# Ring banks filled ahead, alternating slots, and four buffers instead of two in a two-layer graph network kernel

## The chip, the cores and the metric

The kernel runs on one core of one Trainium2 chip. The metric is the device time of one execution in microseconds (us), from the first to the last instruction and what lies around them; the median of the runs is compared. Five engines work side by side, each through its own list of instructions in order: TensorE (PE, matrix products), VectorE (DVE), ScalarE (ACT), GpSimd (POOL) and SyncE (SP, which here issues most of the transfers). They wait for each other by semaphores.

## The reference, cut to what matters

Two layers of a graph network over 50,000 nodes with 160 features (64 scalars and 32 vectors of three components) and 25,000 edges. After each layer the input is added and a layer norm is taken.

```
edge_index = stack([src, dst])
# layer 0: message per edge, summed per node, then a tensor product of the node with its sum
m0, m1 = _tp(xj0, xj1, e0, e1, wm000, wm011, wm101, wm110);  d0, d1 = _lin(xj0, xj1, lm0, lm1)
agg = segment_sum(_merge(m0 + d0, m1 + d1), row);            a0, a1 = _split(agg)
u0, u1 = _tp(x0, x1, a0, a1, wu000, wu011, wu101, wu110);    ud0, ud1 = _lin(x0, x1, lu0, lu1)
layer0 = x + _merge(u0 + ud0, u1 + ud1)
x = layernorm(x + layer0)
# layer 1: gated convolution over the edges
x = layernorm(x + layer1(x, edge_attr_3, edge_attr_64, weights, edge_index))
# _tp, with y1 and x1 of three components:
out0 = einsum('eu,ev,uvw->ew', x0, y0, w000) + INV_SQRT3 * einsum('euk,evk,uvw->ew', x1, y1, w110)
out1 = einsum('eu,evk,uvw->ewk', x0, y1, w011) + einsum('euk,ev,uvw->ewk', x1, y0, w101)
```

The second `_tp` of layer 0, 64 x 64 x 64 and its relatives, is the bulk of the arithmetic. It is linear in the messages, so the kernel takes it per edge and sums afterwards.

## The kernel before

The program has four stages, one after the other: `layer0_edges`, `nodes_middle` (the linear part on all nodes and the first layer norm), `layer1_edges`, and `nodes_last` (skip weights, gate and the second layer norm).

**layer0_edges** goes over the edges in NB = 50 blocks of 500 edges (T = 4 tiles of P = 125). A block is a fixed list of 36 slots, `SLOTS`, four times a pattern of nine. A slot is one of three kinds, and each is a chain PE, DVE, PE:

- "z": PE fills both halves of a PSUM ring bank with partial products (`fill`, line 672), DVE multiplies each half by three components (`multiply`, line 774, two instructions) into `pz`, POOL adds them (`z_sums`, line 527, three instructions), and PE contracts each of the three sums into `acc1` (`contract`, line 701, "sel" units k = 0, 1, 2). `pz` has two buffers.
- "x0": SP loads a replicated row pair `sx0` from memory, DVE multiplies it by `a0P` (line 791), PE contracts the two halves into `acc0` (line 693, two "w" units). Four buffers.
- "x1": PE fills a ring bank (line 680), DVE multiplies (line 791), PE contracts two "w" units (line 693). Three buffers.

The ring has two banks, used in turn by the z and x1 slots (`RING_SLOTS`). Units go to 64 columns of the PE array each, alternating between the two halves (`COLUMN`).

PE's own order is written out by `main` of the tensor block: at slot j it issues the fill of slot j, then sums of the block before (`SUM_AT`), then preparation jobs of the block after (`PREP_AT`), then the units whose time `_at` in `UNITS` is j. All sums and jobs go through one PSUM bank, `small`: PE writes it, ACT copies it out (lines 942, 945, 980), and only then may PE write the next. There are 16 jobs and 4 sums in a block. ACT goes through the slots in its own order; at slot 3 it waits for the gathered rows of the next block (`part_0`), at slot 4 it copies the first sum. DVE has two subtractions for the jobs (`input_low`, at `LOW_AT`).

```
    _at = _base + {1: 3, 2: 5, 3: 5, 5: 7, 6: 8, 7: 10, 8: 10}.get(_p, 0)
...
SUM_AT = [4, 5, 6, 7]
PREP_AT = [9, 13, 14, 15, 17, 18, 19, 20, 21, 22, 27, 28, 29, 30, 31, 32]
```

**nodes_middle** and **nodes_last** go over the nodes in 100 iterations of 500. In `nodes_middle` PE turns the rows and applies the weights, DVE adds (y, line 1320) and takes the moments (lines 1324 and 1327), ACT takes the deviation (line 1286), DVE the reciprocal and offset (lines 1332 and 1334), and ACT writes three of four normalized tiles (line 1293), DVE the fourth. DVE's `moments` of iteration b+1 comes before its `normed` of b, and waits until the tiles of b-1 are written, since y has two buffers. `nodes_last` is alike: DVE adds the skip part (line 1993), z (line 2000), the moments, and the offset (line 2011); POOL makes the gated f (lines 1969 and 1970) and the power (line 1960); ACT writes four tiles (line 1931). z has two buffers. SP loads eight iterations ahead and stores the result, two iterations to a transfer.

Of the kernel before, what the change touches and what calls it, by code (L numbers as in the profile page):

```python
# [133 lines left out]
def layer0_edges(nc, tools, x, x0_d, upd, agg, upd_r, agg_r, src_v, dst_v, ea4_v, ea3_v, srcT, unitT, N, NB, RN,  # L134
# [204 lines left out]
    def _(sp):  # L339
# [40 lines left out]
        def main(b, q, more=True, more2=True, zeros={}):  # L380
# [3 lines left out]
            for s in range(NX0):  # L384
# [10 lines left out]
                if more and s == 5:  # L395
                    x0_store(b + 1, 1 - q)
# [364 lines left out]
    def _(dve):  # L761
# [6 lines left out]
        def multiply(b, q, j):  # L768
            if SLOTS[j][0] == "z":
                of = ring[RING_SLOTS.index(j) % 2]  # L770
# [397 lines left out]
def nodes_middle(nc, tools, x_v, upd_v, x1_v, NBN, ident, identb, w_lin):  # L1168
# [957 lines left out]
```

## Time and profile before

| | |
|---|---|
| median of 3 runs | 5673.74 us (5672.8 to 5678.09) |
| the profiled execution: its own time, its span | 5684.19 us, 5682.3 us |
| granted TensorE clock, mean | 0.972 |
| busy PE, DVE, POOL, ACT | 87%, 73%, 67%, 32% of the span |
| layer 0's edges | from the start to about 3870 us |
| middle nodes | about 3920 to 4330 us |
| layer 1's edges | about 4330 to 5200 us |
| last nodes | about 5200 to 5682 us |

How to read it: the profile is one execution, and a clock of 1.00 is 2.4 GHz, 0.50 is 1.2 GHz. "Idle before" is the time in which an engine did nothing before an instruction, with what ended it. A busy share is a mean over stages with different limits.

### The profile page before, as it was taken

How to read it: one execution, taken by the hardware profiler on the slowest of the kernel's cores; microseconds unless marked ns; L12 is line 12 of the kernel's file. 1: busy time of each engine (PE TensorE's matmuls, PEld its weight loads, DVE VectorE, ACT ScalarE, POOL GpSimd, SP SyncE). 2: the span in 40 equal slices, each digit the busy share in tenths (PEclk: the TensorE clock that was granted, in tenths of full speed). 3: DMA queues.
4: the chain of work that ended last, by engine and by line, in shares of the span. 5: the costliest groups of instructions: out<-in, count | busy, mean ns of one | idle time of the engine just before them, and what ended most of it. 6: DMA issues, size and time to landing. Idle time of an engine off the chain costs nothing. (4 is left out here: it accounts for less than half of the span.)

```text
span 5682.3 us, 93665 instructions
## 1 busy us (share of the span) xinstructions
PE 4926.9 (87%) x23998; PEld 2484.9 (44%) x23998; DVE 4152.1 (73%) x5976; ACT 1830.3 (32%) x4258; POOL 3780.0 (67%) x3465
## 2 busy tenths in 40 slices
PE   2889999999999999999999999996886999996776
PEld 1333333333333333333333333333554766674554
DVE  3777877788788778778877878885665666564777
ACT  1222222222222222222222222222554444443555
POOL 3577777777777777777777777762001888885555
PEclk9999999999999999999999999998998999998999
DMA  5956666666666656666666666666885666665886
GB/s 152 275 130 137 136 134 136 145 140 136 139 141 137 137 138 134 137 143 141 135 138 139 139 136 138 136 139 159 231 231 129 110 102 105 106 104 126 217 218 182
DMA packets 600882, 836.43 MB, mean 147 GB/s; under 512 B 233378, under 2 KB 525930, under 8 KB 600808
## 3 DMA queue, kind: packets, MB, share of 16 engines
q1 hardware_dynamic: 378920, 748.25, 53.0%
q0 software_dynamic: 214400, 84.80, 10.9%
q10 hardware_dynamic: 7488, 2.51, 0.2%
q8 instruction: 32, 0.52, 0.0%
q14 instruction: 42, 0.34, 0.0%
HBM read 656.26 MB, written 177.06 MB: 147 GB/s over the span
## 5 line engine op out<-in xcount | busy, mean ns | idle before, releaser
L527 POOL TENSOR_TENSOR pz<-pz 128x500 f32<-128x500 f32 x1200 | 1467.7, 1256 | 676.4 <-DVE pz L774 633.3
L693 PE MATMUL acc<-px,w_dir 128*64 128x500 f32 x5600 | 1587.6, 618 | 20.1 <-DVE px L791 20.1
L791 DVE TENSOR_TENSOR px<-ring,a1T 128x1000 f32<-128x1000 f32 x600 | 718.8, 1199 | 552.0 <-PE ring L680 541.4
L791 DVE TENSOR_TENSOR px<-sx,a0P 128x1000 f32<-128x1000 f32 x800 | 917.5, 1188 | 17.6 <-DMA sx<-x_rows 17.6
L774 DVE TENSOR_TENSOR pz<-ring,a1T 128x1500 f32<-128x1500 f32 x400 | 687.2, 1718 | 189.7 <-PE ring L672 189.7
L701 PE MATMUL acc<-pz,sel_w 128*64 128x500 f32 x2400 | 796.4, 598 | 5.7 <-POOL pz L527 5.1
L774 DVE TENSOR_TENSOR pz<-ring,x1T 128x1500 f32<-128x1500 f32 x400 | 684.0, 1710 | 0.0
L680 PE MATMUL ring<-stk,sel_x 96*64 96x500 bf16 x2400 | 659.4, 377 | 0.0
L693 PEld LDWEIGHTS acc<-px,w_dir 128*64 128x64 f32 x5600 | 409.8, 139 | 537.5 <-issue 329.9
L1491 POOL DMA_INDIRECT xg<-x,idst x200 | 256.2, 1281 | 540.2 <-DMA ef<-in_edge_attr_dram 439.6
L516 POOL DMA_INDIRECT upd<-osum,row x200 | 407.5, 2038 | 151.7 <-issue 105.2
L1500 POOL DMA_INDIRECT agg<-osum,row x200 | 410.5, 2052 | 77.7 <-issue 54.5
L701 PEld LDWEIGHTS acc<-pz,sel_w 128*64 128x64 f32 x2400 | 215.1, 142 | 424.9 <-issue 388.4
L680 PEld LDWEIGHTS ring<-stk,sel_x 96*64 96x64 bf16 x2400 | 237.2, 110 | 294.3 <-issue 258.3
L1147 PE MATMUL sbank<-w_skip,nT 128*125 128x192 f32 (+2 forms) x1200 | 228.2, 347 | 99.0 <-ACT nT L1155 99.0
L443 POOL DMA_INDIRECT xs<-in_x_dram,isrc x200 | 249.9, 1249 | 63.0 <-issue 62.7
L672 PE MATMUL ring<-x0hl,w 128*128 128x500 f32 x800 | 289.8, 444 | 0.4 <-PEq L746 0.4
L445 POOL DMA_INDIRECT xd<-in_x_dram,idst x200 | 243.1, 1216 | 60.9 <-DVE px L791 26.8
L942 ACT ACTIVATE a1T<-small 128x500 f32<-128x500 f32 x150 | 88.2, 588 | 566.5 <-PE small L638 566.5
L1147 PE MATMUL ybank<-w_lin,xT 128*125 128x160 f32 (+3 forms) x1200 | 206.4, 328 | 69.0 <-ACT xT L1155 58.9
L672 PEld LDWEIGHTS ring<-x0hl,w 128*128 128x128 f32 x800 | 119.6, 188 | 318.4 <-DVE px L791 179.7
L672 PE MATMUL ring<-a0hl,w 128*128 128x500 f32 x800 | 247.7, 391 | 0.0
(220 smaller groups left out, 7847.9 us busy)
## 6 DMA issues: line engine op xcount, KB each, us to landing
sx<-x_rows SPq DMA_DIRECT2D x1600, 250.0 KB
agg<-zero SPq DMA_DIRECT2D x50, 672.0 KB
al<-agg SPq DMA_DIRECT2D x50, 672.0 KB
shT<-unit_by_tile SPq DMA_DIRECT2D x150, 187.5 KB, 4.1
upd<-zero SPq DMA_DIRECT2D x20, 1400.0 KB
xn<-in_x_dram SPq DMA_DIRECT2D x50, 560.0 KB
un<-upd SPq DMA_DIRECT2D x50, 560.0 KB
x<-x1n SPq DMA_DIRECT2D x50, 560.0 KB
```

The costliest lines, as they stand in the source:

```text
L443: pool.indirect_dma_start(xs[0:P, t, :], None, x, bass.IndirectOffsetOnAxis(ap=isrc[0:P, q, t:t + 1], axis=0)).then_inc(gat[q], 16)
L516: pool.indirect_dma_start(upd, bass.IndirectOffsetOnAxis(ap=row[0:P, q, t:t + 1], axis=0), osum[0:P, t, :], None, compute_op=ALU.add).then ...
L527: pool.tensor_tensor(p[:, k, :], p[:, k, :], p[:, 3 + k, :], ALU.add).then_inc(pool_done, 1)
L672: m = pe.matmul(to[:, i, 0:W], wt[:, part, 4 * g:4 * g + 4, :].rearrange("u w v -> u (w v)"), hl[:, q, :], start=(part == 0), stop=(part = ...
L680: m = pe.matmul(to[64 * h:64 * h + 64, i, 0:W], sel[:, at + 64 * h:at + 64 * h + 64], of, start=True, stop=True)
L693: m = pe.matmul(acc0[at, 0:W], w_dir[:, n, :], (px0 if of == "x0" else px1)[:, i, h, :], start=(u in OPENS), stop=(u in CLOSES))
L701: m = pe.matmul(acc1[at, 0:W], sel_w[:, row:row + M0], pz[:, g % 2, k, :], start=(u in OPENS), stop=(u in CLOSES))
L774: dve.tensor_tensor(p[:, 3 * i:3 * i + 3, :], of[:, i, 0:W].unsqueeze(1).to_broadcast([128, 3, W]), by[:, q, :, :], ALU.mult).then_inc(op_ ...
L791: dve.tensor_tensor(to, of, by, ALU.mult).then_inc(op_done, 1)
L1147: m = pe.matmul(banks[h][0:P, lo:hi], chunks[r0:r1, c, :], w[r0:r1, offsets[n]:offsets[n] + hi - lo], start=(n == 0 or h != APPLY[n - 1][3 ...
L1491: pool.indirect_dma_start(xg[0:P, q, t, :], None, x1, at).then_inc(gat[q], 16)
L1500: pool.indirect_dma_start(agg, bass.IndirectOffsetOnAxis(ap=row[0:P, q, t:t + 1], axis=0), osum[0:P, q, t, :], None, compute_op=ALU.add).t ...
```

## The change

Layer 0. The pattern of nine slots is put in another order, in which no two x0 slots and no two x1 slots are neighbours. `FILL_AT` gives each ring slot the slot at which PE issues its fill: two slots after that of the bank's last user, so up to two slots ahead of its own, within the block. The times of units follow the new order; sums go to slots 4, 6, 8, 10 and the jobs to 12 and 16 to 33. DVE's `multiply` gets explicit waits (`free`) for the buffers of z and x1, which the fill's place had implied. SP stores x0T at its eighth x0 slot instead of the sixth.

Node stages. y, mv, sd, rs and off, and z, mvz, rsz and offz, get four buffers instead of two, and the waits name the iteration four back instead of two.

```
-    SLOTS += [("z", _g), ("x0", 4 * _g), ("x0", 4 * _g + 2), ("x1", (_g, 0), (_g, 1)),
-              ("z", _g + 1), ("x0", 4 * _g + 4), ("x0", 4 * _g + 6), ("x1", (_g, 2), (_g + 1, 2)),
-              ("x1", (_g + 1, 0), (_g + 1, 1))]
+    SLOTS += [("z", _g), ("x0", 4 * _g), ("x1", (_g, 0), (_g, 1)), ("x0", 4 * _g + 2),
+              ("z", _g + 1), ("x1", (_g, 2), (_g + 1, 2)), ("x0", 4 * _g + 4),
+              ("x1", (_g + 1, 0), (_g + 1, 1)), ("x0", 4 * _g + 6)]
...
+FILL_AT = {_j: max(0, min(_j, RING_SLOTS[_n - 2] - (0 if _n >= 2 else NSLOT) + 2)) for _n, _j in enumerate(RING_SLOTS)}
...
-    _at = _base + {1: 3, 2: 5, 3: 5, 5: 7, 6: 8, 7: 10, 8: 10}.get(_p, 0)
+    _at = _base + {1: 3, 2: 4, 3: 5, 5: 7, 6: 8, 7: 9, 8: 10}.get(_p, 0)
...
-SUM_AT = [4, 5, 6, 7]
-PREP_AT = [9, 13, 14, 15, 17, 18, 19, 20, 21, 22, 27, 28, 29, 30, 31, 32]
-LOW_AT = [11, 24]
+SUM_AT = [4, 6, 8, 10]
+PREP_AT = [12, 16, 17, 18, 19, 20, 21, 22, 23, 24, 28, 29, 30, 31, 32, 33]
+LOW_AT = [14, 26]
+
+X0_OUT = 7
...
-                if more and s == 5:
+                if more and s == X0_OUT:
                     x0_store(b + 1, 1 - q)
...
-                if j in RING_SLOTS:
-                    fill(b, q, j)
+                for r in RING_SLOTS:
+                    if FILL_AT[r] == j:
+                        fill(b, q, r)
...
         def multiply(b, q, j):
+            def free(slots, n):
+                at = slots.index(j)
+                last = used(b, LAST_UNIT[slots[at - n]])
+                dve.wait_ge(unit_done, last if at >= n else last - NU)
+
             if SLOTS[j][0] == "z":
+                free(Z_SLOT, 2)
...
-                last = used(b, LAST_UNIT[X0_SLOTS[s - RX0]])
-                dve.wait_ge(unit_done, last if s >= RX0 else last - NU)
+                free(X0_SLOTS, RX0)
...
             else:
+                free(X1_SLOTS, RX1)
...
-    y = sb("y", [128, 2, T, D])
+    y = sb("y", [128, 4, T, D])
...
         def deviation(b, q):
             act.wait_ge(stats, b * 8 + 8)
-            if not early(b, 2):
-                act.wait_ge(rs_ready, b * 2 - 2)
...
-            if not early(b, 2):
-                dve.wait_ge(x1_act, b * 3 - 3)
-                dve.wait_ge(x1_vec, b - 1)
+            if not early(b, 4):
+                dve.wait_ge(x1_act, b * 3 - 9)
+                dve.wait_ge(x1_vec, b - 3)
...
-    z = sb("z", [128, 2, T, D])
+    z = sb("z", [128, 4, T, D])
...
-            if not early(b, 2):
-                hold(pool, ob_ready, b * 4 - 4)
+            if not early(b, 4):
+                hold(pool, ob_ready, b * 4 - 12)
...
-            if not early(b, 2):
-                dve.wait_ge(ob_ready, b * 4 - 4)
+            if not early(b, 4):
+                dve.wait_ge(ob_ready, b * 4 - 12)
```

What moves on PE at slots 4 to 7 of a block is shown next: the sums of the block before. In these rows `small<-fold` is one of the first two sums, `small<-accs,eq` one of the last two, `ring<-stk` an x1 fill, `ring<-x0hl` and `ring<-a0hl` together a z fill, `acc0` a w unit, `acc1` a sel unit. PE before:

```order
L672 MATMUL ring0<-a0hl,w101 128x500 x2
L654 MATMUL small<-fold,acc0T 125x64
L655 MATMUL small<-fold1,acc1T 125x96
L654 MATMUL small<-fold,acc0T 125x64
L655 MATMUL small<-fold1,acc1T 125x96
L654 MATMUL small<-fold,acc0T 125x64
L655 MATMUL small<-fold1,acc1T 125x96
L654 MATMUL small<-fold,acc0T 125x64
L655 MATMUL small<-fold1,acc1T 125x96
L693 MATMUL acc0<-px0,w_dir 64x500 x2
L693 MATMUL acc0<-px1,w_dir 64x500 x2
L701 MATMUL acc1<-pz,sel_w 64x500 x2
```

PE in the changed kernel, at the same slots:

```order
L687 MATMUL ring1<-stk,sel_x1 64x500 x4
L661 MATMUL small<-fold,acc0T 125x64
L662 MATMUL small<-fold1,acc1T 125x96
L661 MATMUL small<-fold,acc0T 125x64
L662 MATMUL small<-fold1,acc1T 125x96
L700 MATMUL acc0<-px1,w_dir 64x500 x2
L700 MATMUL acc0<-px0,w_dir 64x500 x2
L708 MATMUL acc1<-pz,sel_w 64x500 x2
L687 MATMUL ring0<-stk,sel_x1 64x500 x4
L661 MATMUL small<-fold,acc0T 125x64
L662 MATMUL small<-fold1,acc1T 125x96
L661 MATMUL small<-fold,acc0T 125x64
```

The two first sums stood directly behind each other, and now have four w units, two sel units and a fill between them.

The second place is PE at slots 18 and 19 before, where jobs `small<-ident,xe` of the next block stand:

```order
L672 MATMUL ring0<-x0hl,w011 128x500 x2
L672 MATMUL ring0<-a0hl,w101 128x500 x2
L608 MATMUL small<-ident,xe 128x125 x8
L693 MATMUL acc0<-px1,w_dir 64x500 x4
L701 MATMUL acc1<-pz,sel_w 64x500 x2
L608 MATMUL small<-ident,xe 128x125 x4
```

and in the changed kernel, at slots 19 to 22:

```order
L615 MATMUL small<-ident,xe 128x125 x4
L700 MATMUL acc0<-px0,w_dir 64x500 x2
L708 MATMUL acc1<-pz,sel_w 64x500 x2
L679 MATMUL ring0<-x0hl,w011 128x500 x2
L679 MATMUL ring0<-a0hl,w101 128x500 x2
L615 MATMUL small<-ident,xe 128x125 x4
L708 MATMUL acc1<-pz,sel_w 64x500
L615 MATMUL small<-ident,xe 128x125 x4
L700 MATMUL acc0<-px0,w_dir 64x500 x2
L687 MATMUL ring1<-stk,sel_x1 64x500 x4
```

Four transposes are one job, so x8 was two jobs with nothing between; now at least one unit stands between any two. The runs of 64-column units are cut more often by work over all columns: counted in the two orders, such a cut comes 31 times in two blocks before, and 49 times now.

The third place is DVE in one pattern of nine, before (two x0 slots in a row, two x1 slots in a row):

```order
L774 TENSOR_TENSOR pz<-ring1,a1T 128x1500
L774 TENSOR_TENSOR pz<-ring1,x1T 128x1500
L791 TENSOR_TENSOR px0<-sx0,a0P 128x1000 x2
L791 TENSOR_TENSOR px1<-ring0,a1T 128x1000
L791 TENSOR_TENSOR px1<-ring1,a1T 128x1000
```

and now:

```order
L788 TENSOR_TENSOR pz<-ring1,a1T 128x1500
L788 TENSOR_TENSOR pz<-ring1,x1T 128x1500
L805 TENSOR_TENSOR px1<-ring0,a1T 128x1000
L805 TENSOR_TENSOR px0<-sx0,a0P 128x1000
L805 TENSOR_TENSOR px1<-ring1,a1T 128x1000
L805 TENSOR_TENSOR px0<-sx0,a0P 128x1000
```

Each instruction that reads the ring now has one between it and the next that does so, or is a z.

## Rows read from the trace of the kernel before

**Rows 1.** Windows: stretch, us; busy us (instructions) of PE, PEld, DVE, ACT, POOL; PEclk; DMA share; GB/s.
```profile
1400.00:2000.00 600.00, 549.22 (x2518) 229.00 (x2515) 480.23 (x370) 156.67 (x337) 454.13 (x427) 0.98 0.62 138
...
4000.00:4100.00 100.00, 83.21 (x507) 56.92 (x506) 65.61 (x312) 53.75 (x146) 0.00 (x0) 1.00 0.87 231
...
5300.00:5400.00 100.00, 77.96 (x447) 52.97 (x445) 76.79 (x253) 59.81 (x150) 59.37 (x85) 1.00 0.82 218
```

**Rows 2.** Timeline of PE, layer 0: start, us, instruction, [idle before <-releaser].
```profile
2004.35 0.37 PE L632 MATMUL small<-stk,sel_rep 96*128 96x500 bf16 x1 [0.92 <-ACT x1T L942]
...
2021.54 0.40 PE L654 MATMUL small<-fold,acc0T 128*125 128x64 f32 x2 [2.59 <-ACT accs L980]
...
2022.55 3.47 PE L693 MATMUL acc<-px,w_dir 128*64 128x500 f32 x8
...
2033.59 1.90 PE L693 MATMUL acc<-px,w_dir 128*64 128x500 f32 x8
2035.31 1.42 PE L701 MATMUL acc<-pz,sel_w 128*64 128x500 f32 x5
...
2047.44 1.06 PE L693 MATMUL acc<-px,w_dir 128*64 128x500 f32 x4
2048.43 0.72 PE L672 MATMUL ring<-x0hl,w 128*128 128x500 f32 x2
...
2051.34 0.62 PE L608 MATMUL small<-ident,xe 125*128 125x125 f32 x4 [1.31 <-ACT xeT L942]
...
2079.58 0.37 PE L632 MATMUL small<-stk,sel_rep 96*128 96x500 bf16 x1 [0.92 <-ACT x1T L942]
```

**Rows 3.** Windows around the sums of one block, columns as in rows 1.
```profile
2020.00:2022.00 2.00, 0.46 (x4) 0.49 (x5) 2.00 (x2) 1.05 (x2) 1.98 (x2) 1.00 1.02 221
2022.00:2024.00 2.00, 2.00 (x10) 0.90 (x11) 1.56 (x2) 0.95 (x2) 2.00 (x3) 0.68 0.24 58
2024.00:2026.00 2.00, 2.00 (x8) 0.68 (x6) 0.00 (x0) 0.00 (x0) 2.00 (x3) 0.50 0.95 249
```

**Rows 4.** Timeline of ACT at the same place.
```profile
2020.19 0.73 ACT L949 ACTIVATE parts<-xs 125x384 bf16<-125x384 f32 x1 [4.22 <-DMA xd<-in_x_dram,idst]
```

**Rows 5.** Waits, 1000 to 3000 us: total us, times, longest.
```profile
DVE px L791 <- PE ring L680: 289.6, 133, 5.6
...
DVE pz L774 <- PE ring L672: 96.7, 161, 1.0
```

**Rows 6.** Groups of instructions, DVE, page part 5: busy us, mean ns | idle.
```profile
L791 DVE TENSOR_TENSOR px<-ring,a1T 128x1000 f32<-128x1000 f32 x600 | 718.8, 1199 | 552.0 <-PE ring L680 541.4
...
L774 DVE TENSOR_TENSOR pz<-ring,a1T 128x1500 f32<-128x1500 f32 x400 | 687.2, 1718 | 189.7 <-PE ring L672 189.7
```

**Rows 7.** Timeline of POOL, second half of a block.
```profile
2064.70 3.67 POOL L527 TENSOR_TENSOR pz<-pz 128x500 f32<-128x500 f32 x3
...
2073.69 3.65 POOL L527 TENSOR_TENSOR pz<-pz 128x500 f32<-128x500 f32 x3
```

**Rows 8.** Timeline of DVE and ACT, middle nodes.
```profile
4050.65 0.89 DVE L1320 TENSOR_TENSOR y<-ybank,un 125x320 f32<-125x320 f32 x2 [1.23 <-ACT x1n L1293]
...
4054.88 0.89 DVE L1320 TENSOR_TENSOR y<-ybank,un 125x320 f32<-125x320 f32 x2 [1.28 <-ACT x1n L1293]
...
4053.40 1.34 ACT L1293 ACTIVATE x1n<-y,off,rs 125x160 f32<-125x160 f32 x3
```

**Rows 9.** Timeline of DVE and ACT, last nodes.
```profile
5451.59 0.83 DVE L2000 TENSOR_TENSOR z<-f,xl 125x640 f32<-125x640 f32 x1 [0.89 <-ACT ob L1931]
...
5456.28 0.82 DVE L2000 TENSOR_TENSOR z<-f,xl 125x640 f32<-125x640 f32 x1 [0.89 <-ACT ob L1931]
...
5454.49 1.75 ACT L1931 ACTIVATE ob<-z,offz,rsz 125x160 f32<-125x160 f32 x4 [1.90 <-DVE offz L2011]
```

**Rows 10.** Groups of instructions, DVE, last nodes and middle nodes.
```profile
L2011 DVE SCALAR_TENSOR_TENSOR offz<-mvz,rsz 125x4 f32<-125x4 f32 x64 | 39.1, 610 | 0.0
...
L1334 DVE SCALAR_TENSOR_TENSOR off<-mv,rs 125x4 f32<-125x4 f32 x56 | 9.1, 163 | 1.9
```

More of the change, by code:

```diff
@@ L39 @@
 for _g in range(0, GROUPS, 2):
-    SLOTS += [("z", _g), ("x0", 4 * _g), ("x0", 4 * _g + 2), ("x1", (_g, 0), (_g, 1)),
-              ("z", _g + 1), ("x0", 4 * _g + 4), ("x0", 4 * _g + 6), ("x1", (_g, 2), (_g + 1, 2)),
-              ("x1", (_g + 1, 0), (_g + 1, 1))]
+    SLOTS += [("z", _g), ("x0", 4 * _g), ("x1", (_g, 0), (_g, 1)), ("x0", 4 * _g + 2),
+              ("z", _g + 1), ("x1", (_g, 2), (_g + 1, 2)), ("x0", 4 * _g + 4),
+              ("x1", (_g + 1, 0), (_g + 1, 1)), ("x0", 4 * _g + 6)]
 NSLOT = len(SLOTS)
 RX0, RX1 = 4, 3
+X1_SLOTS = [_j for _j, _s in enumerate(SLOTS) if _s[0] == "x1"]
 X0_SLOTS = [_j for _j, _s in enumerate(SLOTS) if _s[0] == "x0"]
@@ L1179, in nodes_middle @@
     xT = sb("xT", [128, 2, 5, P])
-    y = sb("y", [128, 2, T, D])
+    y = sb("y", [128, 4, T, D])
     st = sb("st", [128, T, 6])
-    mv = sb("mv", [128, 2, T, 2])
-    sd = sb("sd", [128, 2, T])
+    mv = sb("mv", [128, 4, T, 2])
+    sd = sb("sd", [128, 4, T])
     eps = sb("eps", [128, 1])
-    rs = sb("rs", [128, 2, T])
-    off = sb("off", [128, 2, T])
+    rs = sb("rs", [128, 4, T])
+    off = sb("off", [128, 4, T])
     xbank = [[bank(f"xbank{d}{i}") for i in range(2)] for d in range(2)]
@@ L1283, in deviation @@
             act.wait_ge(stats, b * 8 + 8)
-            if not early(b, 2):
-                act.wait_ge(rs_ready, b * 2 - 2)
-            act.activation(sd[0:P, q % 2, :], mv[0:P, q % 2, :, 1], ACT.Sqrt, bias=eps[0:P, :]).then_inc(sd_ready, 1)
+            act.activation(sd[0:P, q % 4, :], mv[0:P, q % 4, :, 1], ACT.Sqrt, bias=eps[0:P, :]).then_inc(sd_ready, 1)
         def normed(b, q):
@@ L1292, in normed @@
             for t in range(1, T):
-                act.activation(tiles(x1n, q % 4)[:, t, :], y[0:P, q % 2, t, :], ACT.Identity, bias=off[0:P, q % 2, t:t + 1],
-                               scale=rs[0:P, q % 2, t:t + 1]).then_inc(x1_act, 1)
+                act.activation(tiles(x1n, q % 4)[:, t, :], y[0:P, q % 4, t, :], ACT.Identity, bias=off[0:P, q % 4, t:t + 1],
+                               scale=rs[0:P, q % 4, t:t + 1]).then_inc(x1_act, 1)
         def iteration(b, q, left):
@@ L1329, in normed @@
         def normed(b, q):
-            d = q % 2
+            d = q % 4
             dve.wait_ge(sd_ready, b + 1)
@@ L1930, in result @@
             for t in range(T):
-                act.activation(tiles(ob, q % 4)[:, t, :], z[0:P, q % 2, t, :], ACT.Identity, bias=off[0:P, q % 2, t:t + 1],
-                               scale=rs[0:P, q % 2, t:t + 1]).then_inc(ob_ready, 1)
+                act.activation(tiles(ob, q % 4)[:, t, :], z[0:P, q % 4, t, :], ACT.Identity, bias=off[0:P, q % 4, t:t + 1],
+                               scale=rs[0:P, q % 4, t:t + 1]).then_inc(ob_ready, 1)
         def iteration(b, q, left):
@@ L1955, in power @@
                 hold(pool, pow_ready, b)
-            if not early(b, 2):
-                hold(pool, ob_ready, b * 4 - 4)
-            pool.tensor_scalar(ve[0:P, :], mv[0:P, q % 2, :, 1], EPS, None, ALU.add).then_inc(ve_ready, 1)
+            if not early(b, 4):
+                hold(pool, ob_ready, b * 4 - 12)
+            pool.tensor_scalar(ve[0:P, :], mv[0:P, q % 4, :, 1], EPS, None, ALU.add).then_inc(ve_ready, 1)
             hold(pool, ve_ready, b + 1)
-            pool.tensor_tensor(rs[0:P, q % 2, :], ve[0:P, :], half[0:P, :], ALU.pow).then_inc(pow_ready, 1)
+            pool.tensor_tensor(rs[0:P, q % 4, :], ve[0:P, :], half[0:P, :], ALU.pow).then_inc(pow_ready, 1)
         def gated(b, q):
@@ L1995, in moments @@
         def moments(b, q):
-            d = q % 2
-            if not early(b, 2):
-                dve.wait_ge(ob_ready, b * 4 - 4)
+            d = q % 4
+            if not early(b, 4):
+                dve.wait_ge(ob_ready, b * 4 - 12)
             dve.wait_ge(f_ready, b * 2 + 2)
-            dve.tensor_tensor(z[0:P, d, :, :], f[0:P, d, :, :], tiles(xl, q), ALU.add).then_inc(z_ready, 1)
+            dve.tensor_tensor(z[0:P, d, :, :], f[0:P, q % 2, :, :], tiles(xl, q), ALU.add).then_inc(z_ready, 1)
             hold(dve, z_ready, b + 1)
@@ L2008, in offset @@
         def offset(b, q):
-            d = q % 2
+            d = q % 4
             dve.wait_ge(pow_ready, b + 1)
```

11 lines of the change are left out of this document (6 added, 5 removed).

## The prediction

> **What bounds the kernel now.** I read the busy shares by stage first, then PE's timeline through one block, then who was waited for there, and last the loops of the two node stages.
>
> In layer 0 PE is busy 549.22 of 600 us, DVE 480.23, POOL 454.13 and ACT 156.67, with the transfers at a share of 0.62 [rows 1]. The same wait of PE comes again after 2079.58 - 2004.35 = 75.23 us [rows 2], which is one block of 50. So PE works 549.22/600 x 75.23 = 68.9 us of a block and is idle 6.4. What DVE waits for is PE: 289.6 and 96.7 us in 2000 us, for the ring [rows 5]. The reader should see that DVE's large idle is no loss of its own. PE is the bound, and PE's idle stands where it wants to write the bank `small` again before ACT has emptied it: 0.92, 2.59 and 1.31 us [rows 2].
>
> The longest of these has a second price. After it, eight matmuls of w units take 3.47 us, against 1.90 us for eight of the same at 2033.59 [rows 2]. The granted clock is 0.68 and then 0.50 there [rows 3], which is the lower of the two levels, 1.2 GHz, after a stretch in which PE was busy 0.46 of 2 us. The loss is (1 - 0.68) x 2 + (1 - 0.50) x 2 = 1.64 us a block, near the 3.47 - 1.90 = 1.57 of the eight. Why the 2.59: ACT stood in `part_0`, which waited 4.22 us for gathered rows until 2020.19 [rows 4], and the copy of the first sum is queued behind it, while PE has the second sum directly behind the first.
>
> In the middle nodes no engine is full: PE 83.21, DVE 65.61, ACT 53.75 of 100 us, transfers 0.87 [rows 1]. PE issues 21 matmuls an iteration (4 to keep it warm, 5 transposes, 12 of the weights), so 507 in 100 us are 24.1 iterations of 4.14 us [rows 1]. Each begins with DVE waiting 1.23 us for ACT's tiles of the iteration before [rows 8]. That is a loop: y, moments, deviation, the three tiles (1.34 us), y. In the last nodes it is the same with z: 5456.28 - 5451.59 = 4.69 us an iteration, 0.89 of it being DVE's wait for ACT's four tiles of 1.75 us [rows 9].
>
> **The change part by part.**
>
> *Sums and jobs on PE.* Nothing is added or taken from PE's arithmetic. Before, the two fold sums were adjacent, and so were several jobs. Now at least one unit stands between any two. The shortest separator is a single sel unit of two matmuls, which run one after the other in one column half, so it takes about as long as four that run in pairs: 2048.43 - 2047.44 = 0.99 us [rows 2]. ACT needs about the 0.92 us that PE waited when nothing stood between [rows 2]. So this wait goes nearly everywhere. For the sums, ACT may now be late by the work between them, a fold's own end to the next fold: four w units, two sel units and a fill. Four units in pairs are 2035.31 - 2033.59 = 1.72 us [rows 2], so six are 2.6 and with the fill about 3.0. The wait was 2.59, so it is covered, and with it goes the low clock. I leave 0.5 us of idle in a block (ACT also counts duplicates at slot 17, between two jobs): 6.4 - 0.5 = 5.9 gained, and 1.6 for the clock.
>
> *What the spreading costs.* When a run of column-half units is followed by work over all columns, the last pair is not overlapped: four matmuls then take 0.99, against 1.72/2 = 0.86 within a run [rows 2], so 0.13 a cut. There are 49 - 31 = 18 more cuts in two blocks, 9 in one: 1.2 us lost.
>
> Block: 75.2 - 5.9 - 1.6 + 1.2 = 68.9 us, 6.3 less. Over 49 steps from block to block that is 309 us, taken as 310.
>
> *Early fills, alternation, waits of DVE.* I cost them at nothing, because PE is the bound and its time covers DVE and POOL. DVE needs in a pattern of nine two z (four instructions of 1.72), and seven others of 1.2, or 6.9 + 8.4 = 15.3 us [rows 6], against a mean of 68.9/4 = 17.2 for PE. What must hold is that PE, which stands at slot j, finds slot j-2 done by DVE: for its fill (bank two users back) and for its units (times two slots after their own). DVE can begin slot j when PE has filled at j-2, so it has three slots of PE's time, about 5.7 us, for a z of 3.4 and its neighbour of 1.2. That leaves 5.7 - 3.4 - 1.2 = 1.1 us in the tightest place, and at a block's start, where nothing is filled ahead, about nothing. If the cover is gone, a fill that waits at the head of PE's queue holds the units and jobs behind it, and so ACT, which waits for the jobs; each microsecond is then one of the block. The new wait of DVE for the second-last z's sel units bites at z fills that PE issues just before that very unit: DVE then starts later than its data allow by about that unit, at most the 0.99 us above. Behind it stand DVE's own next slots, and POOL's sums of this z, which wait for it.
>
> *POOL.* In a block's second half its z sums follow each other by 2073.69 - 2064.70 = 8.99 us, with no idle before them [rows 7], because a scatter and two gathers stand between. PE's share of a z slot would be 68.9/8 = 8.6. So POOL falls behind by 0.4 at each of four, 1.6 us, and gets it back in the first half, where its busy total 454.13/600 x 75.23 = 56.9 [rows 1] leaves room. PE contracts a z five or six slots after DVE made it, some 10 us, and POOL needs 3.67. Hidden.
>
> *Transfers of layer 0.* The same bytes in a shorter block: share 0.62 x 75.2/68.9 = 0.68. x0 rows are asked for nine slots ahead, as before. Hidden. The later store of x0T too.
>
> *Middle nodes.* DVE's wait for ACT's last tiles goes: the loop opens. Next is whatever is full first. DVE has 0.656 x 4.14 = 2.7 us, PE 0.832 x 4.14 = 3.4, the transfers 0.87 x 4.14 = 3.6 [rows 1]. An upper bound of the gain is thus 4.14 - 3.4 = 0.7, a lower bound nothing, if the transfers' 0.87 is all they give. I take 3.7, nearest to the row of the transfers: 0.44 x 92 iterations (100 less those in which the loads of the start and the end set the pace, by the eight that are loaded ahead) = 40 us.
>
> *Last nodes.* Likewise: DVE 0.768 x 4.69 = 3.6, PE 0.780 x 4.69 = 3.7, transfers 0.82 x 4.69 = 3.85 [rows 1]. Nothing under 3.85, so at most 0.84; at least nothing. Here DVE's offset of 125x4 takes 610 ns, against 163 for the same form in the middle nodes, where POOL is idle [rows 10]. Without DVE's wait its z could meet POOL's work in the same way, up to 0.45 us an iteration by that difference. I take 4.15, between the transfers' 3.85 and the sum 3.85 + 0.45: 0.54 x 92 = 50 us.
>
> The Trainium skill ("SBUF — State Buffer", Who interferes with whom) says that a DVE instruction with two inputs in SBUF contends with a GpSimd instruction that reads SBUF, and z and the offset are such. By this rule z would be held as the offset is, and the stage would stand at the 4.15 taken; without it, at 3.85, it would gain another 0.3 x 92 = 28 us. Layer 0's multiplications have one input in PSUM and would stay free of it.
>
> *Sum.* 310 + 40 + 50 = 400. The profiled execution took 5684.2, so it would take 5284. The median of the runs is 10.5 below that execution, so **5275 us**.
>
> **The rivals.**
>
> *A, the forecast.* PE nearly without idle in layer 0, both node stages at or near the rate of their transfers: 5275, own range 5220 to 5330. Chance 0.55.
>
> *B, a new wait in layer 0 takes part of it.* PE stops at fills or units for DVE, or at sel units for POOL, 2 us more in a block. For it: margins of about 1 us and less at a block's start, and POOL's 8.99 against 8.6. Against it: DVE with 480.23/600 x 75.23 = 60.2 us and POOL with 56.9 have 9 and 12 us to spare in a block [rows 1]. 49 x 2 = 98: 5373. Chance 0.2.
>
> *C, the node stages give nearly nothing,* since 0.87 and 0.82 of the transfers is what they can do beside their stores. Against it: shares of 0.95 and 1.02 stand in rows 3. 5275 + 70 = 5345. Chance 0.13.
>
> *D, better than forecast:* no clock loss, no cuts' cost, transfers at full rate and no collisions. 60 in layer 0, 50 in the nodes: 5165. Chance 0.08.
>
> *E, the other side: slower.* One mechanism: PE's early fill waits at the head of its queue for DVE, whose z waits for sel units that stand behind that very fill. Each turn of this loop adds to all twenty fills of a block. It decides when the sum passes (310 + 90)/49 = 8.2 us a block, 0.41 for each fill; at 0.6 each it is 12 us a block, so 49 x (12 - 6.3) = 279 slower in layer 0, less 90: 5863. Against it: the unit waited for belongs to a z four to five slots older, whose POOL sums are long made. Chance 0.03. That the change does nothing needs PE not to be the bound: 0.01.
>
> **How the numbers follow.** A measurement here can tell 0.2%, 11 us. Faster 0.96, same 0.01, slower 0.03. The range 5200 to 5400 holds A, B and C and cuts D and E and the outer parts of B. The bounds of the unknown costs (nodes 0 to (0.7 + 0.84) x 92 = 142 us against the 90 taken, layer 0's leftover idle 0 to 2 us) lie within it or near.
>
> **What would show it.** PE busy in layer 0 above 97% of a block of 68 to 70 us; no idle over 1 us before a fold; a granted clock near 1.00 throughout; DVE idle still put down to the ring; in the node stages no DVE wait for ACT's tiles, and a transfer share above 0.93. I would be wrong if PE idle moved to units or fills (released by DVE or POOL), if the low clock came back, or if ACT's wait for gathered rows still held the second sum.

## The result, and the profile after

The changed kernel takes 5266.03 us (median of 4 runs, 5263.28 to 5268.23), the one before 5675.89 (4 runs, 5672.8 to 5678.09). The ratio is 0.9278, 95% interval 0.9262 to 0.9294. The forecast was 5275, range 5200 to 5400. The profiled execution has a span of 5265.0 us, against 5682.3, a difference of 417.3.

**Where the time came from.** Four marks cut both traces at the same instructions: PE's last w unit, the first y of the middle nodes, ACT's last x1n, and ACT's first and last ob. The last column is the forecast.

| stretch | before | after | difference | forecast |
|---|---|---|---|---|
| start to the last w unit (layer 0) | 3866.0 | 3593.9 | -272.1 | -310 |
| gap to the first y | 47.8 | 48.4 | +0.6 | |
| middle nodes, to the last x1n | 416.1 | 335.1 | -81.0 | -40 |
| layer 1's edges, to the first ob | 884.4 | 876.9 | -7.5 | 0 |
| last nodes, first to last ob | 463.3 | 406.0 | -57.3 | -50 |

The median was met to 9 us, but two of the terms were wrong by about 40 us in opposite directions. That the sum came out so near is luck.

Windows of the changed kernel, one for each of the three in [rows 1] and with the same columns (busy us with instructions of PE, PEld, DVE, ACT, POOL; PEclk; DMA share; GB/s):

```profile
1400.00:2000.00 600.00, 594.19 (x2736) 234.50 (x2734) 515.67 (x403) 171.00 (x371) 490.61 (x465) 1.00 0.65 150
...
3700.00:3800.00 100.00, 100.00 (x632) 70.92 (x631) 84.32 (x391) 67.26 (x182) 0.00 (x0) 1.00 0.99 289
5000.00:5100.00 100.00, 87.88 (x510) 60.39 (x510) 83.90 (x291) 68.09 (x172) 68.20 (x98) 1.00 0.92 249
```

PE is busy 99% of this stretch of layer 0 and 100% of that of the middle nodes. The timeline of PE in one block of layer 0, the counterpart of [rows 2]:

```profile
2009.76 0.38 PE L639 MATMUL small<-stk,sel_rep 96*128 96x500 bf16 x1
...
2024.12 0.43 PE L661 MATMUL small<-fold,acc0T 128*125 128x64 f32 x2
...
2024.83 0.41 PE L662 MATMUL small<-fold,acc1T 128*125 128x96 f32 x2
2025.16 1.90 PE L700 MATMUL acc<-px,w_dir 128*64 128x500 f32 x8
2026.89 1.01 PE L708 MATMUL acc<-pz,sel_w 128*64 128x500 f32 x4
2027.73 0.59 PE L687 MATMUL ring<-stk,sel_x 96*64 96x500 bf16 x4
2028.25 0.43 PE L661 MATMUL small<-fold,acc0T 128*125 128x64 f32 x2
...
2051.84 0.62 PE L615 MATMUL small<-ident,xe 125*128 125x125 f32 x4 [0.55 <-issue]
...
2078.69 0.39 PE L639 MATMUL small<-stk,sel_rep 96*128 96x500 bf16 x1
```

The block is 2078.69 - 2009.76 = 68.93 us. No idle stands before the second fold sum (2028.25), and the eight w units ahead of it take 1.90 us, where they took 3.47. One idle of 0.55 us is left in the block, and nobody else's lateness ends it. ACT at the same place, against [rows 4]:

```profile
2025.70 0.75 ACT L963 ACTIVATE parts<-xs 125x384 bf16<-125x384 f32 x1 [2.14 <-DMA xd<-in_x_dram,idst]
2026.34 0.43 ACT L994 ACTIVATE accs<-small 125x320 f32<-125x320 f32 x1
```

ACT still stands at the gathered rows, for 2.14 us, and has copied the first sum only at 2026.8. PE has units and a fill to do until 2028.25. The lateness was not removed, it was covered.

DVE's waits in 1000 to 3000 us (total us, times, longest), the counterpart of [rows 5]:

```profile
DVE pz L788 <- PE acc L708: 171.1, 87, 2.4
DVE px L805 <- PE ring L687: 43.8, 58, 0.8
DVE pz L788 <- PE ring L679: 38.4, 29, 1.3
```

The ring waits fell from 289.6 and 96.7 us to 43.8 and 38.4. In their place stands the new wait for sel units, three times a block. It costs nothing while PE is the bound.

DVE in the middle nodes, against [rows 8], and in the last nodes, against [rows 9]:

```profile
3799.73 0.49 DVE L1332 TENSOR_TENSOR y<-ybank,un 125x320 f32<-125x320 f32 x1 [0.25 <-PE ybank L1161]
...
3803.08 0.49 DVE L1332 TENSOR_TENSOR y<-ybank,un 125x320 f32<-125x320 f32 x1 [0.25 <-PE ybank L1161]
...
5053.79 0.81 DVE L2012 TENSOR_TENSOR z<-f,xl 125x640 f32<-125x640 f32 x1
```

The wait of 0.89 us for ACT's tiles is gone in the last nodes. In the middle nodes the wait of 1.23 us is nearly gone: what is put down to ACT's tiles there comes to 4.2 us, in 11 waits, where it was 120.9 us in 98. A middle iteration takes 3.35 us in these rows, and DVE's y now waits for PE.

What a middle iteration runs through now is seen when one round is followed from engine to engine (the second y above, at 3803.08, stands between the second and the third row):

```profile
3799.86 0.56 ACT L1168 ACTIVATE xT<-xbank 128x500 f32<-128x500 f32 x1
...
3800.98 2.06 PE L1161 MATMUL ybank<-w_lin,xT 128*125 128x160 f32 x12
...
3804.64 0.41 DVE L1339 BATCH_NORM_AGGREGATE mv<-st 125x2 f32<-125x6 f32 x4
...
3805.09 0.30 ACT L1298 ACTIVATE sd<-mv,eps 125x4 f32<-125x4 f32 x1 [1.12 <-DVE mv L1339]
...
3805.34 1.34 ACT L1305 ACTIVATE x1n<-y,off,rs 125x160 f32<-125x160 f32 x3
3806.59 0.56 ACT L1168 ACTIVATE xT<-xbank 128x500 f32<-128x500 f32 x1
```

ACT copies the turned rows (xT), PE makes y from them, DVE adds and takes the moments, ACT waits for these, writes the deviation and the tiles of the iteration before, and only then copies the turned rows of two iterations on. That is a second loop, 3806.59 - 3799.86 = 6.73 us for two iterations, 3.37 for one.

### The profile page after: what moved, and what is told of

Its sections match the earlier page's. It is cut to its first block and busy times, and to the rows that moved or that the text cites. A ratio compares the mean times of both kernels' runs of the same rounds, so it can differ in the third digit from the quotient of the medians.

```text
span 5265.0 us, 94511 instructions
## 1 busy us (share of the span) xinstructions
PE 4903.9 (93%) x23998; PEld 2399.2 (46%) x23998; DVE 4101.4 (78%) x5976; ACT 1827.8 (35%) x4258; POOL 3785.4 (72%) x3465
## 3 DMA queue, kind: packets, MB, share of 16 engines
q0 software_dynamic: 214400, 84.80, 11.6%
## 5 line engine op out<-in xcount | busy, mean ns | idle before, releaser
L700 PE MATMUL acc<-px,w_dir 128*64 128x500 f32 x5600 | 1501.9, 599 | 1.2 <-DVE px L805 1.2
L805 DVE TENSOR_TENSOR px<-sx,a0P 128x1000 f32<-128x1000 f32 x800 | 947.3, 1184 | 22.6 <-DMA sx<-x_rows 21.0
L708 PE MATMUL acc<-pz,sel_w 128*64 128x500 f32 x2400 | 830.3, 592 | 15.7 <-POOL pz L534 15.4
L700 PEld LDWEIGHTS acc<-px,w_dir 128*64 128x64 f32 x5600 | 345.7, 135 | 443.2 <-issue 341.4
L687 PE MATMUL ring<-stk,sel_x 96*64 96x500 bf16 x2400 | 392.3, 377 | 2.6 <-DVE pz L788 2.6
L708 PEld LDWEIGHTS acc<-pz,sel_w 128*64 128x64 f32 x2400 | 197.1, 136 | 382.8 <-issue 273.6
L687 PEld LDWEIGHTS ring<-stk,sel_x 96*64 96x64 bf16 x2400 | 143.4, 111 | 333.7 <-issue 305.6
L450 POOL DMA_INDIRECT xs<-in_x_dram,isrc x200 | 249.7, 1248 | 63.0 <-issue 48.4
L956 ACT ACTIVATE xeT<-small 128x500 f32<-128x500 f32 x200 | 117.4, 587 | 327.7 <-PE small L615 327.7
```

The costliest lines, as they stand in the source:

```text
L450: pool.indirect_dma_start(xs[0:P, t, :], None, x, bass.IndirectOffsetOnAxis(ap=isrc[0:P, q, t:t + 1], axis=0)).then_inc(gat[q], 16)
L687: m = pe.matmul(to[64 * h:64 * h + 64, i, 0:W], sel[:, at + 64 * h:at + 64 * h + 64], of, start=True, stop=True)
L700: m = pe.matmul(acc0[at, 0:W], w_dir[:, n, :], (px0 if of == "x0" else px1)[:, i, h, :], start=(u in OPENS), stop=(u in CLOSES))
L708: m = pe.matmul(acc1[at, 0:W], sel_w[:, row:row + M0], pz[:, g % 2, k, :], start=(u in OPENS), stop=(u in CLOSES))
L805: dve.tensor_tensor(to, of, by, ALU.mult).then_inc(op_done, 1)
```

## The experiments

Times are medians, and ratios are to the kernel before as it ran beside them. A "block" is the mean distance of ACT's copies of acc0T between 1000 and 3000 us of the trace, and PE's busy and idle us in a block are taken over the same 25 to 28 blocks: 74.71 us before (busy 68.29, idle 6.42), 68.92 after the change (68.27 and 0.65). The first two blocks are longer in both kernels, 171.1 us together before and 171.1 after, so a mean over all of layer 0 would mix them in. The kernel before took 5692.55 us beside e1 to e4, 5686.81 beside e5 to e8, 5674.91 beside e9 to e11 and 5677.15 beside e12. So times of different groups compare to about 0.3% only, and the ratios are the better measure.

**The three parts alone.** e1 is the changed kernel with both node stages as before; e2 and e3 are the kernel before with one new node stage each.

```
e1:  -    y = sb("y", [128, 4, T, D])      +    y = sb("y", [128, 2, T, D])     (and z, the waits)
e2:  -    y = sb("y", [128, 2, T, D])      +    y = sb("y", [128, 4, T, D])     (and the waits)
e3:  -    z = sb("z", [128, 2, T, D])      +    z = sb("z", [128, 4, T, D])     (and the waits)
```

> Layer 0's part of the change alone; the two node stages keep two buffers. The stages follow one another, so if their gains add, this kernel keeps layer 0's 272 us (last w matmul at 3593.9 instead of 3866.0 us) and is at about 5675 - 272 = 5403 us. If instead a part of the node stages' gain comes from what layer 0 leaves behind (transfers still under way, a warm clock), it is below 5395.

> Four buffers in the middle nodes alone. Theory: this gives the whole 81 us by which that stage is shorter after the change (416.1 to 335.1 us), so about 5595 us, with PE at 100% and 3.32 us an iteration. Rival: half of it (the 40 us that I had forecast by a limit of the transfers at 3.7 us) belongs to the buffers and the rest to the neighbouring stages: 5635 us.

> Four buffers in the last nodes alone. Theory: 57 us (463.3 to 406.0), so about 5618 us, with an iteration of 4.12 us. Rival: the 7.5 us by which layer 1's edges were shorter, too, belong to it, and it gives 65: 5610 us.

| | us | ratio, interval | its stage |
|---|---|---|---|
| e1 | 5407.09 | 0.9497 (0.9470 to 0.9523) | block 68.92 us |
| e2 | 5603.5 | 0.9851 (0.9826 to 0.9876) | x1n, first to last, 409.9 to 329.1 us |
| e3 | 5630.52 | 0.9891 (0.9871 to 0.9912) | ob, first to last, 463.3 to 407.0 us |

The three ratios multiply to 0.925, where all together gave 0.928, which is within their intervals. So the parts are independent as far as this can tell, and in the traces each is worth what the table of stages says.

**Two ways to take the fold wait alone.** Both are the kernel before with one edit. e4 moves the later sums and nothing else. e5 leaves PE's order alone and lets ACT copy both fold sums before it waits for gathered rows (its copies of the sums now stand ahead of `part_0`).

```
e4:
-SUM_AT = [4, 5, 6, 7]
+SUM_AT = [4, 6, 7, 8]
e5, ACT:
-                if more and j == 3:
-                    part_0(b + 1, 1 - q)
-                if more and j == 5:
-                    part_1(b + 1)
...
+                if more and j == 5:
+                    part_0(b + 1, 1 - q)
+                    part_1(b + 1)
```

> The kernel before with the sums at slots 4, 6, 7, 8 instead of 4, 5, 6, 7, and nothing else: the second fold sum now has two x0 slots' units and sel units before it. Theory: PE's wait of 2.59 us a block and the low clock after it (1.6 us a block) both go, 4.2 x 49 = 205 us, less what moves elsewhere: 5470 to 5500 us, mean clock above 0.98. Rival (the gain of layer 0 comes mainly from early fills and the alternating order): at most 50 us, 5625 us or more, since the wait comes back one place later.

> The kernel before, with ACT's waits for the gathered rows (part_0) and its follower part_1 moved behind the copy of the second sum; PE's order is untouched and the two fold sums stay adjacent. Theory: the 2.59 us were mostly ACT's queue behind part_0; what is left is the plain round through ACT of about 0.9 us, and the clock stays up: 49 x (2.59 - 0.9 + 1.6) = 160 us less, about 5515 us. Rival: the adjacency alone makes the wait and the low clock, so nothing changes: 5670 us. A third: POOL's split, which needs part_0, becomes late and PE waits for it: over 5690 us.

e4: 5522.91, 0.9697 (0.9672 to 0.9722), block 71.13. e5: 5542.99, 0.9745 (0.9729 to 0.9761), block 71.73. PE's waits in 1000 to 3000 us, of the kernel before and then of e4:

```profile
PE small L654 <- ACT accs L980: 61.3, 27, 2.7
PE small L608 <- ACT xeT L942: 34.9, 27, 1.3
PE small L632 <- ACT x1T L942: 24.8, 27, 0.9
PE small L608 <- POOL xe L475: 24.1, 24, 1.0
PE small L638 <- ACT a1T L942: 20.7, 27, 0.8
```

```profile
PE small L608 <- ACT xeT L942: 36.2, 28, 1.3
PE small L608 <- POOL xe L475: 26.1, 26, 1.0
PE small L632 <- ACT x1T L942: 25.7, 28, 0.9
PE small L638 <- ACT a1T L942: 21.5, 28, 0.8
...
PE small L654 <- ACT accs L980: 0.8, 3, 0.3
```

One wait of five went, and the block got 3.58 us shorter, although the wait was only 61.3/27 = 2.3 us. The rest is PE's busy time, which is 66.93 us a block in e4 against 68.29, or 1.36 less, with the granted clock at 1.00 in this stretch and 0.98 before. So the clock has a price beside the wait, in a kernel in which only sums have moved. e5 shows it with PE's order untouched: busy 66.79 us, 1.50 less. It keeps 0.77 us of wait, because its two sums are still adjacent.

**The early fills, out and alone.** e6 is the changed kernel with each fill at its own slot. e7 is the kernel before (its slots, sums and jobs) with early fills and the waits `free`.

```
e6:
-FILL_AT = {_j: max(0, min(_j, RING_SLOTS[_n - 2] - (0 if _n >= 2 else NSLOT) + 2)) for _n, _j in enumerate(RING_SLOTS)}
+FILL_AT = {_j: _j for _j in RING_SLOTS}
e7, against e1:
-SUM_AT = [4, 6, 8, 10]
+SUM_AT = [4, 5, 6, 7]
... (SLOTS, PREP_AT, LOW_AT, unit times and X0_OUT as before)
```

> The changed kernel, but each ring bank is filled at its own slot instead of up to two slots ahead; order of slots, units, sums and jobs as changed. Theory of my prediction (early fills give DVE the lead it needs, but cost and give nothing of their own as long as PE is the bound): the lead shrinks from three slots of PE's time to one, a z of 3.4 us no longer fits, and PE waits for DVE in each z slot by 1 to 2 us: 8 x 1.5 x 49 = 590 us slower, about 5850 us. Rival (the spreading of sums and jobs does it all): 5266 to 5300 us.

> Early fills and their explicit waits alone, in the kernel before: slots, units, sums, jobs and node stages as before. Theory: PE's idle was at the bank of the jobs, which this leaves alone, so 5650 to 5680 us. Rival: DVE's 386 us of waiting for the ring in 2000 us was part of the path, and its removal gives 50 us or more: below 5620 us.

e6: 5339.38, 0.9392 (0.9376 to 0.9408), block 70.38. Early fills are worth 1.5 us a block in the new order, 73 us by the medians and 65 by the ratios. The 590 us expected for their absence were far off, and the rival's 5266 to 5300 us was missed as well. PE's work in a block is almost unchanged (68.38 us), its idle is 1.99 us, and its waits are short and spread. The largest is that of a job for DVE's subtraction (`x0hl`):

```profile
PE small L615 <- DVE x0hl L774: 22.8, 29, 0.8
PE small L615 <- ACT stk L956: 17.9, 28, 0.7
PE small L661 <- ACT accs L994: 9.3, 17, 1.0
```

e7: 5743.13, 1.0096 (1.0079 to 1.0113). The same edit alone makes the old order slower, by 1.5 us a block (76.20), and both expectations, 5650 to 5680 us and below 5620 us, were missed. PE's waits, and ACT in front of the longest of them:

```profile
PE small L661 <- ACT accs L994: 110.8, 26, 4.8
PE small L615 <- ACT xeT L956: 28.0, 27, 1.1
PE small L639 <- ACT x1T L956: 9.8, 26, 0.4
```

```profile
2047.05 0.72 ACT L963 ACTIVATE parts<-xs 125x384 bf16<-125x384 f32 x1 [4.48 <-DMA xd<-in_x_dram,idst]
```

The small waits shrank (x1T from 0.9 to 0.4, POOL's xe gone), and what they gave moved to the fold wait, which grew from 2.3 to 4.3 us (110.8/26): PE comes sooner to a place where ACT stands until rows are there. Its idle is 6.30 us a block against 6.42, so that is a draw. The loss is in the busy time, 69.91 against 68.29, at a mean clock of 0.96. The longer idle is followed by more time at 1.2 GHz: 5.5 us a block in 1000 to 3000 us, against 3.1 before. At half speed these 2.4 us more cost at most 1.2 of the 1.62. No run explains the rest; the early fills also cut the runs of units more often in this order.

**Sums back together.** e10 is the changed kernel with the first two sums adjacent again.

```
-SUM_AT = [4, 6, 8, 10]
+SUM_AT = [4, 4, 8, 10]
```

> The changed kernel with the first two sums directly behind each other again (slots 4, 4, 8, 10 instead of 4, 6, 8, 10). Theory (adjacent sums make PE wait for ACT, which stands at the gathered rows of the next block, and the idle lets the clock fall): PE waits some 1.7 us a block, from 2025.2 where the first fold ends to about 2026.9 where ACT has copied it, 83 us over 49 blocks, so 5349; with the low clock after it, 1.6 us a block as in the kernel before, 5427. Rival (it was the early fills and not the place of the sums that removed the wait): no idle, 5266.

e10: 5435.13, 0.9574 (0.9558 to 0.9590), block 72.21. The upper number of the theory (5427) is met. Timeline of PE, then two windows behind it:

```profile
2025.10 0.40 PE L661 MATMUL small<-fold,acc0T 128*125 128x64 f32 x2 [1.43 <-ACT accs L994]
...
2026.12 3.12 PE L700 MATMUL acc<-px,w_dir 128*64 128x500 f32 x8
```

```profile
2026.00:2028.00 2.00, 2.00 (x8) 0.64 (x9) 1.93 (x2) 1.78 (x4) 2.00 (x2) 0.66 0.21 53
2028.00:2030.00 2.00, 2.00 (x8) 0.62 (x6) 0.00 (x0) 0.00 (x1) 2.00 (x3) 0.50 0.27 50
```

One number put back brings the wait, the clock of 0.66 and 0.50, and the slow units: of 3.29 us a block, 1.70 are idle (2.35 against 0.65) and 1.59 are busy time (69.86 against 68.27).

**What binds the node stages now.** The 4 warming matmuls of an iteration became 2.

```
-STIR = 4
+STIR = 2
```

> The changed kernel with two instead of four matmuls an iteration whose result is thrown away (they only keep PE busy) in both node stages; no result changes. In the middle nodes PE is now at 100% and the transfers at a share of 0.99. If PE binds (0.43 us less an iteration): the middle stage goes from 3.32 to about 2.9 us, 42 us less, total 5225 us or lower with the last nodes' part. If the transfers bind at 289 GB/s, as I now think: the middle stays within 5 us, and the last nodes (0.91) gain at most 15 us: 5250 to 5266 us. If the clock falls for want of work, it is slower: over 5280 us.

e8: 5257.85, 0.9243 (0.9228 to 0.9259), under the changed kernel by 8 us of the medians or 0.4% by the ratios, so hardly more than can be told. Its windows in the middle and the last nodes:

```profile
3700.00:3800.00 100.00, 90.40 (x569) 64.83 (x568) 84.31 (x392) 67.30 (x181) 0.00 (x0) 1.00 1.00 287
5000.00:5100.00 100.00, 80.04 (x462) 57.23 (x462) 81.12 (x297) 68.28 (x173) 68.64 (x97) 0.98 0.91 251
```

With PE down from 100 to 90 us the middle nodes are no faster (338.6 us against 335.1), so PE's 100% was not the bound. They move 287 GB/s at a transfer share of 1.00, and the expectation took that share for the bound. The traces speak against it. In both kernels no engine waits for a load between 3700 and 3900 us. By the landing events in the traces, from the ninth pair of iterations on, PE's rows land 6 to 7.5 us after they are asked for and 8 to 9.5 us before PE turns them, and DVE's `un` 11 to 13 us before its y. The slack does not shrink through the stage, as it would if the transfers were behind. And more was moved at the same share: 311 GB/s at 1.00 in 3670 to 3680 us of the changed kernel.

What is left is the loop through ACT, PE and DVE shown above. In e8 it takes the same time: ACT's copies of turned rows begin at 3773.36 and, two iterations on, at 3780.10 us, 6.74 us apart. PE, with less to do, now waits for these copies (38 times in 3700 to 3900 us, 0.8 us at the longest). No run makes a link of this loop shorter, so that it sets the pace is read from the rows and not shown by an experiment.

The last nodes took 398.1 us against 406.0 with the smaller STIR (and 403.5 against 406.6 in e11 against e9, below), so there PE was still in the chain.

**Units merged.** The changed kernel leaves eight sel units (k = 2) in a block alone between work over all columns; one of two matmuls takes 1.05 us where four in pairs take 1.01. e9 puts them into the next run of units. e11 is e9 with STIR = 2. e12 is e11 with the two units at slots 20 and 29 back in their place.

```
e9:
-            _at = _base + ((5, 5, 6) if _p == 0 else (10, 10, 11))[_k]
+            _at = _base + ((5, 5, 7) if _p == 0 else (10, 10, 10))[_k]
e12:
+            _at = _base + ((5, 5, 7) if _p == 0 else (10, 10, 11 if _base in (9, 18) else 10))[_k]
```

> The changed kernel with other times for the sel units: both k=2 units of a pattern go into a run of units with its neighbours, where now eight of them in a block stand alone. Theory (a lone unit of two matmuls works in one column half while the other is empty, and costs 0.84 to 0.98 us, as much as two units side by side): up to four such places a block are saved, 4 x 0.84 = 3.4 us, times 49 = 165 us, about 5100 us, and PE's busy time a block falls from 68.9 towards 65.5. Rival 1, the two halves are not balanced by it, or the lone unit costs only its own columns: 5266, no change. Rival 2, POOL's third sum comes later than slot 10 of its pattern now asks, or ACT is late for a job that has lost its separator, so PE waits up to 0.9 us in up to eight places: 5266 - 165 + 350 = 5450 at the worst, slower.

> Both edits that could be faster than the changed kernel: the paired units of e9 and STIR = 2 instead of 4 in the node stages (e8, 5257.85). If they add: e9's time less 8 us, about 5090 if e9 does what its theory says; 5258 if e9 does nothing. If they don't add, it is e9's own time within 0.2%.

> e11 with two of the eight moved sel units put back: those at slots 20 and 29, where a job stands at the slot and the next job at the one behind it. Theory (in e9 and e11 PE gained about 1.2 us of work a block from merged units and lost 1.9 us to ACT's copies, 1.07 before an xe job and 0.77 before an a1T job, exactly where the lone unit had stood between two jobs): both waits go, six of the eight merges stay, so 0.9 us a block under the kernel with STIR = 2 alone (5257.85), 49 x 0.9 = 44, 5214. Rival 1 (merging the units makes DVE or POOL late and the waits would appear elsewhere): 5258 or above, up to e11's 5296. Rival 2 (most of the 1.2 came from those two units): between 5235 and 5258.

| | us | ratio, interval | block | PE busy, idle |
|---|---|---|---|---|
| e9 | 5302.23 | 0.9341 (0.9323 to 0.9360) | 69.64 | 67.2, 2.4 |
| e11 | 5296.23 | 0.9325 (0.9309 to 0.9341) | 69.63 | 67.2, 2.4 |
| e12 | 5218.77 | 0.9200 (0.9187 to 0.9212) | 68.15 | 67.5, 0.6 |

e9 was a miss: 36 us slower by the medians, not 165 faster. PE's work fell by 1.0 us a block, not 3.4: six sel matmuls in a row take 1.84 us where four take 1.01, so the third unit still has a half to itself, and only the end of the run is saved. And two waits came back, (31.0 + 22.3) us in 2000, or 1.9 a block. e11 is 6 us under e9, near the 8 us that adding its two edits would give. PE in e9:

```profile
2064.50 1.84 PE L708 MATMUL acc<-pz,sel_w 128*64 128x500 f32 x6
...
2067.28 0.59 PE L615 MATMUL small<-ident,xe 125*128 125x125 f32 x4
2068.94 0.62 PE L615 MATMUL small<-ident,xe 125*128 125x125 f32 x4 [1.07 <-ACT xeT L956]
```

The lone unit had stood between these two jobs. It looked like waste and was ACT's cover. With it back at the two places where a job stands on either side, e12 keeps 0.8 us a block of the 1.0 and none of the waits (the 1.2 and 0.9 of its expectation were taken from a mean over all of layer 0). It is the fastest version, 0.8% below the changed kernel by the ratios, of which the smaller STIR has a part.

## Why the prediction was right, and where it was wrong

**Layer 0, the mechanism: right.** PE was the bound, its idle stood at `small`, and the longest idle cost the clock too. e4 and e10 show both from either side: taking the fold wait alone out of the kernel before gives 3.6 us a block, putting it back into the changed one costs 3.3.

**Layer 0, the size: 6.3 us a block forecast, 5.79 measured, and 310 us forecast for the stage, 272 measured.** The idle term was right: 5.9 against 6.42 - 0.65 = 5.77. So was the clock's 1.6, against 1.36 in e4, 1.50 in e5 and 1.59 in e10. Together with the cuts the busy time was forecast to fall by 1.6 - 1.2 = 0.4, and it fell by 0.02. That leaves 1.3 to 1.6 us for the cuts, where 9 x 0.13 = 1.2 was taken. This is a remainder; no run counts cuts alone. The 75.23 us of [rows 2] was also a longer block than the mean of 74.71.

The other step that failed is "over 49 steps from block to block". The first two of these steps gained nothing (171.1 us in both kernels), which is 2 x 5.79 = 12 of the 38 us that were missing. In the changed kernel PE waits there three times for POOL's sums, 15.4 us in all and 11.6 the longest. The forecast priced the start of the stage at nothing. The other 25 us are 49 x (6.3 - 5.79).

**Early fills at nothing: wrong as a step.** They cost nothing and stand in no row of PE as a gain, but without them e6 loses 1.5 us a block. The forecast came out right since it took the idle of the whole new order as 0.5, whatever brought it about. The step should have asked what makes jobs and units late when a fill comes just ahead of its multiplication. In e6 the largest of these waits is for DVE's subtraction.

**DVE's new wait: its size was wrong, its harmlessness right.** "At most the 0.99 us above", that unit's own time, was forecast; the wait is up to 2.4 us, 87 times in 2000 us. Between fill and unit stands a job as well:

```profile
2004.94 0.62 PE L679 MATMUL ring<-a0hl,w 128*128 128x500 f32 x2
2005.39 1.00 PE L645 MATMUL small<-xeT,msg_k 128*128 128x500 f32 x2
2006.32 1.05 PE L708 MATMUL acc<-pz,sel_w 128*64 128x500 f32 x2
```

```profile
2007.50 1.72 DVE L788 TENSOR_TENSOR pz<-ring,a1T 128x1500 f32<-128x1500 f32 x1 [2.43 <-PE acc L708]
```

**Middle nodes: 40 us forecast, 81 measured.** The failed step is "0.87 x 4.14 = 3.6", the transfers' busy share taken as time that they need, and with it the 3.4 us from PE as the least: the iteration is 21 x 100/632 = 3.32 us, below both. An iteration moves 231 GB/s x 4.14 us = 956 KB, and the transfers followed the shorter iteration to 289 GB/s (956/3.32 = 288). Scaled from 231 GB/s at 0.87 they would have stopped at 266. So a share of busy time is no measure of the rate that is left, and a share of 0.99 doesn't show a bound either: no engine waits for a load. PE's busy time had slack as well: 83.21/507 = 164 ns a matmul before, 100/632 = 158 after. The forecast opened DVE's loop, looked for the next engine or queue to be full, and did not look for a next loop. The one through ACT, PE and DVE, 3.37 us an iteration by the rows shown, fits the 3.32 us; that it sets the pace was not tested.

**Last nodes: 50 us forecast, 57 measured.** An iteration is 21 x 100/510 = 4.12 us, where 4.15 was taken. The number is right and its reason is not. z was to be held by POOL as the offset is, and it takes 813 ns now, against 825 before. VectorE and then POOL in the changed kernel:

```profile
5056.00 0.64 DVE L2023 SCALAR_TENSOR_TENSOR offz<-mvz,rsz 125x4 f32<-125x4 f32 x1
...
5060.51 0.81 DVE L2023 SCALAR_TENSOR_TENSOR offz<-mvz,rsz 125x4 f32<-125x4 f32 x1
```

```profile
5055.89 0.72 POOL L1981 TENSOR_TENSOR f<-al,sg 125x256 f32<-125x256 f32 x1 [1.36 <-ACT sg L1936]
...
5060.43 0.88 POOL L1982 TENSOR_TENSOR f<-al,sg 125x384 f32<-125x384 f32 x1
```

The offset ends at 5056.64 and 5061.32, each time as POOL's f does (5056.61, 5061.31). z reads f, so it can never run beside the f of its own iteration. The Trainium skill ("SBUF — State Buffer", Who interferes with whom) says that a DVE instruction with two SBUF inputs contends with a GpSimd instruction that reads SBUF. The offset agrees; z, at its 5053.79 beside POOL's rsz from 5053.50 to 5054.54, was not longer, though rsz reads SBUF too, so here the rule held for f alone. What sets the 4.12 us is only partly settled: e8 shows that PE has a part in it, and no engine waits for a transfer in 4900 to 5200 us.

**Layer 1's -7.5 us is no effect.** From its first to its last scatter the unchanged code took 781.3 us before and 774.4 after, and between 769.0 (e3) and 787 (e4) in the other kernels.

**The rivals and the signs.** B did not come: from 1000 to 3000 us of the changed kernel PE waits for no other engine; only in the first two blocks it waits for POOL and DVE, some 20 us in all. C did not come: the node stages gave 81 and 57 us. But the forecast's own "at or near the rate of their transfers" is not what the node stages show. Two of the named signs failed: the larger part of DVE's idle is put down to the sel units (171.1 us) and not to the ring, and the last nodes' transfer share is 0.92, under the 0.93 asked.

**The other side.** Rival E, the loop at the head of PE's queue, did not come. The slower side that did exist was another: e7 shows that early fills alone lose 1%, by way of the gathered rows and the clock. The prediction named "ACT's wait for gathered rows" only as something that would make it wrong, and gave it no price.

## What to carry to other kernels

A wait at a small shared bank is better covered than shortened: put work of the bound engine between two users of the bank, and price the low clock behind the wait with it. An edit that speeds the engine up to such a wait may lose by itself and gain with the spreading, so try the parts together as well as alone. When an engine's share or the transfers' share is near 1, ask whether anyone waits for it before it is called the bound. And before a lone, inefficient instruction is merged away, look at what stands on either side of it.

## What the runs showed of the hardware

- After about 1.4 us of idle ahead of the second fold sum, in e10, with PE busy 0.90 us of the 2 us in 2024 to 2026, the granted clock was 0.66 and then 0.50 in the next two windows, so 2.4 GHz fell to 1.2. The idle of 1.07 us in e9 left the mean clock of its 1000 to 3000 us at 1.00.
- The transfers of the middle nodes ran at 287 to 289 GB/s at a share of 0.99 to 1.00, with no engine waiting for a load in 3700 to 3900 us, at 231 GB/s before with 0.87, and at 311 for 10 us with 1.00. The share is not proportional to the rate, and a full one is no proof that the transfers are the bound.
- The same 125x4 instruction of DVE (`offz`, 100 times in the changed kernel) took from 0.13 to 0.82 us. Half of them took over 0.3 us, and each of these ended within 0.03 us of one of POOL's f. DVE's z (125x640) began 97 times while POOL's rsz was still running and took 0.81 to 0.82 us.
